# Attention heads turned by 32x32 block transposes on VectorE instead of a ScalarE copy and two DMAs

### What does this kernel compute?

```python
def _L0_xattn_ref(Q_input, K_input, V_input, Wq, bq, Wk, bk, Wv, bv, Wo, bo):
    ...
    scores = jnp.einsum('bhqd,bhkd->bhqk', Q, Kp) / jnp.sqrt(jnp.float32(HEAD_DIM))
    weights = jax.nn.softmax(scores, axis=-1)
    attn = jnp.einsum('bhqk,bhkd->bhqd', weights, V)
    attn = attn.transpose(0, 2, 1, 3).reshape(b, n_q, EMBED_DIM)
    return attn @ Wo.T + bo
...
def _L0_ffn_ref(x, Wr, br, W1, b1, W2, b2):
    scores = jnp.einsum('bh,he->be', x.mean(axis=1), Wr) + br
    top1 = jnp.argmax(scores, axis=-1)
    ...
    h = jax.nn.relu(jnp.einsum('bnh,bhf->bnf', x, w1) + c1[:, None, :])
    out = jnp.einsum('bnf,bfh->bnh', h, w2) + c2[:, None, :]
    return out
x = x + _L0_xattn_ref(_layernorm(x), ctx_1024, ctx_1024, ...)
x = x + _L0_ffn_ref(_layernorm(x), ...)
```

### Which lines change?

P.V now gives, for a pair of heads, 16 numerators and 16 sums in adjacent rows of a block of 32 partitions. VectorE transposes the 128x512 result from PSUM in 32x32 blocks, so that tokens lie in partitions, between the second and third row maximum. It inverts 128x32 sums after the fourth, GpSimd multiplies with the reciprocal broadcast over the 8 features of a head, and VectorE transposes 128x256 back at the end of its step. ScalarE's copy, both DMAs and the reciprocal of 128x256 are gone. GpSimd's product moves one step earlier, ahead of the second LayerNorm of t-3. Output rows, weights and biases are ordered to fit.

```diff
-        v_all = sb("v_all", [P, B, PAIRS, 2 * HD, 2])
+        v_all = sb("v_all", [P, B, PAIRS, 4 * HD])
...
-        heads_sb = sb("heads_sb", [P, 2, TOK])
-        numer = sb("numer", [P, 2, TOK])
-        denom = sb("denom", [P, 2, TOK])
-        inv_sum = sb("inv_sum", [P, TOK])
+        heads_t = sb("heads_t", [P, 2, BLOCKS, 2, 4 * HD])
+        inv_sum = sb("inv_sum", [P, 2, 2 * BLOCKS, 2])
+        heads_n = sb("heads_n", [P, 2, 2 * BLOCKS, 2 * HD])
         attn_t = sb("attn_t", [P, TOK])
...
-            def split_heads(n):
-                sp.wait_ge(heads_out, n + 1)
-                if n >= 2:
-                    sp.wait_ge(inv_done, n - 1)
-                sp.dma_start(denom[:, n % 2], heads_sb[1::2]).then_inc(denom_in, 16)
-                if n >= 2:
-                    sp.wait_ge(attn_done, n - 1)
-                sp.dma_start(numer[:, n % 2], heads_sb[0::2]).then_inc(numer_in, 16)
...
             def normalise_heads(n):
+                par = n % 2
                 pool.wait_ge(inv_done, n + 1)
-                pool.wait_ge(numer_in, 16 * (n + 1))
-                if n >= 1:
-                    pool.wait_ge(o_proj, n)
-                nc.gpsimd.tensor_tensor(attn_t[:], numer[:, n % 2], inv_sum[:], ALU.mult).then_inc(attn_done, 1)
+                if n >= 2:
+                    pool.wait_ge(attnt_done, n - 1)
+                numer = heads_t[:, par].rearrange("p b a r -> p (b a) r")[:, :, 0:2 * HD]
+                nc.gpsimd.tensor_tensor(heads_n[:, par].rearrange("p g (h d) -> p g h d", d=HD),
+                                        numer.rearrange("p g (h d) -> p g h d", d=HD),
+                                        inv_sum[:, par].unsqueeze(3).to_broadcast([P, 2 * BLOCKS, 2, HD]),
+                                        ALU.mult).then_inc(attn_done, 1)
...
-                if live(t - 3):
-                    normalise_heads(t - 3)
                 if live(t - 5) and t > RAMP:
                     add_b2(t - 5)
                 for a, b in SCALE_AT.get(t, ()):
                     scale1(a, b)
                 if live(t - 2):
                     add_bo(t - 2)
+                    normalise_heads(t - 2)
...
-            def copy_heads(n):
-                act.wait_ge(pv_done, n + 1)
-                if n >= 1:
-                    act.wait_ge(numer_in, 16 * n)
-                    act.wait_ge(denom_in, 16 * n)
-                nc.scalar.copy(heads_sb[:], bank_g[:]).then_inc(heads_out, 1)
...
-                if live(t - 2):
-                    copy_heads(t - 2)
...
-                                          v_all[:, n, c].rearrange("p r k -> p (r k)"), probs_t[:, c, :],
+                                          v_all[:, n, c], probs_t[:, c, :],
...
-                pe.wait_ge(attn_done, n + 1)
+                pe.wait_ge(attnt_done, n + 1)
                 if live(n + 1):
                     pe.wait_ge(heads_out, n + 2)
...
+            def heads_by_token(n):
+                par = n % 2
+                dve.wait_ge(pv_done, n + 1)
+                if n >= 2:
+                    dve.wait_ge(attn_done, n - 1)
+                nc.vector.transpose(heads_t[:, par], bank_g.rearrange("p a (b t) -> p b a t", t=32)
+                                    ).then_inc(heads_out, 1)
+
             def invert_sums(n):
-                dve.wait_ge(denom_in, 16 * (n + 1))
+                par = n % 2
+                dve.wait_ge(heads_out, n + 1)
+                sums = heads_t[:, par].rearrange("p b a r -> p (b a) r")[:, :, 2 * HD:4 * HD:HD]
+                nc.vector.reciprocal(inv_sum[:, par], sums).then_inc(inv_done, 1)
+
+            def heads_by_feature(n):
+                dve.wait_ge(attn_done, n + 1)
                 if n >= 1:
-                    dve.wait_ge(attn_done, n)
-                nc.vector.reciprocal(inv_sum[:], denom[:, n % 2]).then_inc(inv_done, 1)
+                    dve.wait_ge(o_proj, n)
+                nc.vector.transpose(attn_t[:], heads_n[:, n % 2].rearrange("p g r -> p (g r)")).then_inc(attnt_done, 1)
...
                     add_y(t - 6)
                 if live(t):
                     reduce_max(t, (0, 1))
+                if live(t - 2):
+                    heads_by_token(t - 2)
                 if live(t - 4) and not late(t - 4):
                     route_logits(t - 4)
                 if t == 1:
                     low_k(2)
                 if live(t):
                     reduce_max(t, (2, 3))
+                if live(t - 2):
+                    invert_sums(t - 2)
                 if live(t - 4) and not late(t - 4):
                     route_best(t - 4)
                 if live(t + 1) and 0 <= t < RAMP:
...
                 if live(t - 2):
-                    invert_sums(t - 2)
+                    heads_by_feature(t - 2)
...
-    out_order = by_slot.transpose(0, 3, 1, 4, 2).reshape(D)
+    out_order = by_slot.transpose(0, 3, 2, 1, 4).reshape(D)
...
-    parts["v_fill"][:, 1::2] = by_key
+    parts["v_fill"][:, 2 * HD:] = by_key
```

More of the change, by code:

```diff
@@ L42, in xattn_moe_kernel @@
     PAIRS = HEADS // 2
+    BLOCKS = TOK // 32
     SCALE = 1.0 / float(np.sqrt(np.float32(HD)))
@@ L161, in xattn_moe_kernel @@
         y_out = [sem(f"y_out{k}") for k in range(2)]
-        numer_in = sem("numer_in")
-        denom_in = sem("denom_in")
         qzero_done = sem("qzero_done")
@@ L175, in xattn_moe_kernel @@
         qlo_done = sem("qlo_done")
+        heads_out = sem("heads_out")
         inv_done = sem("inv_done")
+        attnt_done = sem("attnt_done")
         x1_done = sem("x1_done")
@@ L193, in xattn_moe_kernel @@
         exp_done = sem("exp_done")
-        heads_out = sem("heads_out")
         xn2t_done = sem("xn2t_done")
@@ L331, in _ @@
                     store_y(t - 6)
-                if live(t - 2):
-                    split_heads(t - 2)
                 if live(t + 1) and t < RAMP:
@@ L413, in fill_v @@
             def fill_v(c):
-                mine = v_all[:, PIECE * c:PIECE * (c + 1)].rearrange("p b c r k -> p (b c) (r k)")
+                mine = v_all[:, PIECE * c:PIECE * (c + 1)].rearrange("p b c r -> p (b c) r")
                 nc.gpsimd.tensor_copy(mine, const("v_fill").unsqueeze(1).to_broadcast([P, PIECE * PAIRS, 32])
@@ L498, in v_of @@
                     rows = slice(HALF * h, HALF * (h + 1))
-                    mine = v_all[rows, PIECE * c:PIECE * (c + 1)].rearrange("p b c r k -> p (b c) r k")
-                    nc.scalar.copy(mine[:, :, HD * h:HD * (h + 1), 0],
+                    mine = v_all[rows, PIECE * c:PIECE * (c + 1)].rearrange("p b c r -> p (b c) r")
+                    nc.scalar.copy(mine[:, :, HD * h:HD * (h + 1)],
                                    v_bank(c)[rows].rearrange("p (c d) -> p c d", d=HD)).then_inc(v_act, 1)
```

### Where does the old version spend its time?

One profiled execution on the slowest core, in us unless ns is written; L12 is line 12 of the kernel. 1 busy time (PEld: TensorE's weight loads), 2 busy tenths in 40 slices (PEclk: granted clock), 3 DMA queues, 4 the chain that ended last, 5 costly groups with the idle time before them and its releaser, 6 DMA issues.

```text
span 168.9 us, 4124 instructions
## 1 busy us (share of the span) xinstructions
PE 148.9 (88%) x1226; PEld 112.8 (67%) x1226; DVE 120.9 (72%) x334; ACT 110.7 (66%) x278; POOL 108.4 (64%) x186
## 2 busy tenths in 40 slices
PE   7879189797649999999999999999998999779793
PEld 5546055454527878788787878787876777558583
DVE  4579753889596898989898987979797926453211
ACT  3224766868667879889896969787593846243440
POOL 7265777077565799898987777473835585595210
PEclk9999857999995999999999999999999999999999
DMA  5837426374324645564727465564636444355141
GB/s 162 202 124 245 162 66 252 131 236 146 123 53 163 177 152 194 172 194 139 239 97 257 134 211 191 177 205 159 208 128 204 138 167 124 144 169 171 45 162 33
DMA packets 24582, 27.27 MB, mean 161 GB/s; under 512 B 4464, under 2 KB 19952, under 8 KB 24560
## 3 DMA queue, kind: packets, MB, share of 16 engines
q1 hardware_dynamic: 22704, 26.13, 47.0%
q10 hardware_dynamic: 1856, 0.88, 2.0%
HBM read 12.58 MB, written 2.10 MB: 87 GB/s over the span
## 4 chain that ended last, share of the span: by engine, by line
PE 67%; ACT 9%; POOL 7%; DVE 6%; issue 6%; DMA 2%; SPq 0%; ACTq 0%; POOLq 0%; DVEq 0%
PE bank_g L804 15%; PE bank_g L692 10%; PE bank_c L776 6%; PE bank_g L742 6%; PE bank_d L776 5%; PE bank_q L755 5%; PE bank_e L729 4%; POOL xn L402 4%; PE bank_a L729 3%; PE bank_a L673 3%; PE bank_f L820 3%; DMA ctx_sb<-in_ctx_t 2%; ACT probs_t L522 2%; POOL rstd L396 2%; ACT hid_t L562 2%
## 5 line engine op out<-in xcount | busy, mean ns | idle before, releaser
L804 PE MATMUL bank_g<-ew,hid_t 128*128 128x128 f32 x256 | 32.5, 280 | 1.4 <-ACT hid_t L562 1.2
L804 PEld LDWEIGHTS bank_g<-ew,hid_t 128*128 128x128 f32 x256 | 30.3, 191 | 4.1 <-issue 4.0
L995 DVE RECIPROCAL inv_sum<-denom 128x256 f32<-128x256 f32 x16 | 27.7, 1732 | 0.1
L402 POOL TENSOR_SCALAR xn<-x,mv,rstd 128x128 f32<-128x128 f32 x32 | 25.3, 799 | 1.7
L916 DVE TENSOR_TENSOR y_sb<-bank_g,x_b 128x256 f32<-128x256 f32 x16 | 6.8, 425 | 18.7 <-PE bank_g L804 17.9
L439 POOL TENSOR_TENSOR x_b<-x,ew 128x256 f32<-128x256 f32 x16 | 11.7, 730 | 11.1 <-DMA ew<-in_experts 10.5
L562 ACT ACTIVATE hid_t<-bank_c,ew 128x256 f32<-128x256 f32 x32 | 13.5, 475 | 8.1 <-PE bank_c L776 8.1
L530 ACT COPY heads_sb<-bank_g 128x512 f32<-128x512 f32 x16 | 9.4, 586 | 14.0 <-PE bank_g L692 14.0
L393 POOL TENSOR_TENSOR ve<-mv,eps_sb 128x2 f32<-128x2 f32 x16 | 3.1, 197 | 24.0 <-DVE mv L965 24.0
L692 PE MATMUL bank_g<-probs_t,v_all 128*32 128x256 f32 x256 | 17.7, 395 | 0.7 <-ACT v_all L500 0.3
L776 PE MATMUL bank_c<-xn_t,ew 128*128 128x256 f32 x64 | 16.6, 382 | 0.0
(11 more groups left out here) (96 smaller groups left out, 398.4 us busy)
## 6 DMA issues: line engine op xcount, KB each, us to landing
q_stack<-q_parts SPq DMA_DIRECT2D x48, 128.0 KB, 2.3
ew<-in_experts SPq DMA_DIRECT2D x16, 320.0 KB, 3.0
ew<-in_experts SPq DMA_DIRECT2D x16, 258.0 KB, 2.7
denom<-heads_sb SPq DMA_DIRECT2D x16, 128.0 KB, 2.1
numer<-heads_sb SPq DMA_DIRECT2D x16, 128.0 KB, 2.1
out_y<-y_sb SPq DMA_DIRECT2D x16, 128.0 KB, 2.0
x_sb<-in_x SPq DMA_DIRECT2D x2, 768.0 KB, 4.9
k_stack<-k_parts SPq DMA_DIRECT2D x6, 128.0 KB, 2.1
```

Of the source, the lines that this page charges most:

```text
L402: nc.gpsimd.tensor_scalar(xn2[:, par, q, :], x1[:, n % 3, q, :], mv2[:, par, q, 0:1], rstd2[:, par, q, :], ALU.subtract, ALU.mult).then_in ...
L804: mm = nc.tensor.matmul(bank_g[:, 0, q * P:(q + 1) * P], hid_t[:, c, q * P:(q + 1) * P], w2_of(par, c), start=(c == 0 and q == 0), stop=(c ...
L995: nc.vector.reciprocal(inv_sum[:], denom[:, n % 2]).then_inc(inv_done, 1)
```

### How long did it take before?

| What | Value |
| --- | --- |
| time of three runs | 168.59, 168.96, 170.85 us; median 168.96 |
| span of the profiled execution | 168.9 us |
| busy: PE, DVE, ACT, POOL | 148.9, 120.9, 110.7, 108.4 us |
| ScalarE's copy of P.V's result (L530) | 16 times 586 ns, 9.4 us |
| GpSimd's product with the reciprocals (L432) | 16 times 732 ns, 11.7 us |
| DMAs of sums and of numerators | 16 each of 128 KB, 2.1 us from issue to landing |
| granted TensorE clock | nine tenths of full speed or more in most slices of the span |

### What happened to the run time?

Slower: a run takes 4.1% more time than it did.

The changed kernel took 176.95 us (median of four runs, 176.46 to 177.47) against 169.89 us for the kernel before (median of four, three of them those of the table above): ratio 1.041, 95% interval 1.034 to 1.049. Thirteen later runs of the kernel before have a median of 169.70 us. The profiled executions span 174.7 and 168.9 us.

A forecast was written before the change was run, and what follows sets the result against it. TensorE and the VectorE-GpSimd chain to xn2 were taken as nearly tied bounds. 169.0 + 6.8 (nine full steps) - 0.5 (first steps) + 0.7 (two steps before the steady ones) gave 176.0 us, range 171.5 to 181.5 in 8 of 10.

The forecast's parts named there:

- What bounds the kernel: In steady steps, TensorE's products and the chain from VectorE through GpSimd to xn2's transpose bound the kernel almost at once.
- the slack: Ahead of the residual on VectorE: added work has 0.1 to 0.2 us of room before TensorE waits.
- The sizes of the new operations: On VectorE: first transpose 0.65 us, 32-column reciprocal 0.22, transpose back about 0.35; the first two about 0.9 with gaps.
- The step: Each steady step grows by about 0.75 us after the slack, nine full steps by 6.8 us.
- The first steps: ScalarE's missing copy gives perhaps 0.5 us back; the two steps before the steady ones lose some 0.7 us.
- The end: Last product is done at 151.38, before the projection at 151.86, so the shorter way gains almost nothing.

### Why was the prediction right, and where its terms were off?

The change made the kernel slower because it moved VectorE work from a place where nothing waited to one ahead of a chain that TensorE waits for. The removed reciprocal of 128x256, 1.73 us, stood at the end of VectorE's step. The new transpose of P.V.'s result (0.71 us) and the new short reciprocal (0.33 us) stand between the row maxima and the residual addition. From that addition a chain runs through the statistics, GpSimd's normalisation of xn2 and TensorE's transpose of it, which TensorE does before it begins the next step. Before, the chain ended about when TensorE's last product did; after, TensorE is done with the product and waits some 0.40 us (0.73 in one step) for xn2. In the nine steps in which every stage of the pipeline has work (59.15 to 128.94 us before, 56.64 to 134.13 after) VectorE worked 5.0 us less, and these steps took 7.70 us more, 77.49 for 69.79.

That placement is the cause was shown by moving equal work. The kernel before, with ScalarE's copy and the DMAs kept, the reciprocal cut to 32 columns, and a spare transpose and short reciprocal of other data put where the change has its own, took 177.4 us (169.7 without all this); with the same two at the end of VectorE's step it took 170.0. In the changed kernel one more transpose ahead of the residual made 183.8 us, and at the end of the step 177.0, where the changed kernel itself took 176.95.

- **What bounds the kernel: right, but for the slack.** The prediction said that TensorE and the chain through VectorE and GpSimd were nearly tied, with 0.1 to 0.2 us of slack before work ahead of the residual would count. There was next to none: the transpose of xn2 begins 0.05 us behind GpSimd's end before (97.51 to 97.56 us) and 0.06 after (82.07 to 82.13), and 3.99 us behind the residual both times. TensorE was busy in 69.46 of 69.79 us of the nine steps before, and in 71.24 of 77.49 after; the granted clock was 1.00 both times.
- **The sizes of the new operations: a little low.** Said were 0.65 us for the first transpose, 0.22 for the short reciprocal and 0.35 for the transpose back; they took 0.710, 0.335 and 0.417. The reciprocal was scaled by its length: an eighth of the columns took a fifth of the time. VectorE starts an operation a little before the one ahead of it has ended (the short reciprocal at 77.59, where the fourth maximum ends at 77.66), and in seven of the nine steps the two moved the residual by 0.81 us (3.62 to 3.63 us behind the first maximum, where it was 2.81), so the 0.9 us said for them was slightly high.
- **The step: right in kind, low in size.** Said were 0.75 us a step and 6.8 us in nine; they were 0.86 and 7.70. In seven of the nine steps the growth is 0.79 to 0.84 us, the whole shift of the residual, as no slack took anything off it; two steps, of 8.78 and 8.87 us, grew by 0.94 and 1.10, and the cause of the rest in these stays open.
- **The first steps: the gain about right, the loss not seen.** Said were 0.5 us back from ScalarE's missing copy and 0.7 us lost in the two steps before the full ones. The first three steps with P.V. became 0.53 us shorter (6.08 to 5.93, 6.72 to 6.53 and 8.54 to 8.35 us). The shorter reciprocal is not the reason: in the kernel before with the reciprocal cut to 32 columns, the copy kept and the spare transpose and reciprocal at either place, they took 6.08 to 6.10, 6.72 to 6.73 and 8.54 us. That leaves the copy, the DMAs and GpSimd's earlier product, which no run told apart. The fourth step, the last before the full ones, went from 10.49 to 9.86 us, but the granted clock was 0.84 in it before and 1.00 after. From 51 to 54 us the kernel before had 0.50 of full speed (the lower level, 1.2 GHz), behind a stretch from 49 to 50 us in which TensorE was busy for 0.17 us; its P.V. took 1.62 us there against 1.07. The changed kernel with a spare transpose at the end of the step had 0.84 as well in its fourth step, and took 10.88 us. So the clock alone can make the 0.63 us, and whether the change costs something in that step is open. The long reciprocal ran from 48.52 to 50.24 us in the kernel before, ahead of row maxima whose scores began at 48.66, but it held up nothing that counts: P.V. began 1.95 us behind the scores before and after.
- **The end: said to be worth almost nothing, 0.61 us longer.** Of this 0.46 us lies in the step with the last row maxima (8.08 to 8.54 us from its scores to the next P.V.), where TensorE waited 0.65 us for xn2: the same shift as in the full steps, which the prediction did not count there. The cause of the rest stays open.

Of the sum, 7.70 - 1.16 + 0.61 = 7.15 us stands against 7.0 in the prediction, and the medians differ by 7.06; the two profiled executions differ by 5.8, as the start of the span, which has none of the new work, was 1.35 us shorter after. That the sum is so near is partly luck: the full steps and the end cost more than said, and of what the first steps gave back 0.63 us goes with a clock that differed.

A rule of the Trainium skill fits (Perfetto Trace Analysis, Optimization Strategies): when the matmul engine is idle, work on those engines that block the critical path. The trace agrees: with 9.2 us less work on VectorE and 7.4 us less on ScalarE TensorE was kept no busier, and 0.81 us put on the path in a step cost 0.86 on average.

Not tried was the first transpose behind the residual in the changed kernel: the output projection waits for that transpose to empty the bank, and the residual for the projection, so with this use of the banks each would wait for the other. The short reciprocal is no part of that circle; moving it alone behind the residual was not tried either.

### What carries over to other kernels?

Before trading one operation for others, look at where in its engine's fixed order each stands and who waits behind it. An operation at the end of a step may be far longer than its replacements and still be the cheaper one. To see whether a place has room, put a spare operation of the same size there in the old kernel, and take out what the change would remove: here the place alone told 177.4 from 170.0 us.

### What did the runs show of the hardware?

- VectorE's fp32 reciprocal took 1732 ns for 256 columns and, in the five other kernels, 295 to 335 ns for 32, so an estimated 6.2 to 6.4 ns a column ((1732 - 335)/224 and (1732 - 295)/224), with some 90 to 135 ns that stay whatever the length.
- VectorE's transpose of 32x32 blocks took 417 to 419 ns for 128x256 and, by what stood around it, 645 to 701 ns for 128x512, both from SBUF, so 0.9 to 1.1 ns a column; from PSUM 128x512 took 710 ns. The Trainium skill says that this transpose sustains one element per cycle and lane (Vector Engine (DVE) Microarchitecture Reference, 3.8 The reshape front-end and per-opcode configuration). How long a cycle of VectorE is, no run here shows, so the slope does not test it.
- GpSimd's product of 128x256 became shorter, 732 to 629 ns, when its second operand was 128x32 broadcast over 8 columns. Its first operand and its result changed their layout too, and no run told these apart.
